# Attention and mlp layers of a hybrid block merged into two blocks without barriers between the layers

**Profile.** One profiled execution on the slowest core, in us unless ns is written; L12 is line 12 of the kernel. 1 busy time (PEld: TensorE's weight loads), 2 busy tenths in 40 slices (PEclk: granted clock), 3 DMA queues, 4 the chain that ended last, 5 costly groups with the idle time before them and its releaser, 6 DMA issues. The chain is left out here.

```text
span 4054.0 us, 88278 instructions
## 1 busy us (share of the span) xinstructions
PE 3375.0 (83%) x32970; PEld 2561.1 (63%) x32970; DVE 2647.1 (65%) x5645; ACT 2097.6 (52%) x4823; POOL 1983.6 (49%) x1880
## 2 busy tenths in 40 slices
PE   4888888888888888976997689977897699769987
PEld 3777777777777777843665456644665466446664
DVE  5566666666666666455775467765998577547764
ACT  3566556665555555513665156632443466426661
POOL 3456556666556556423664156632122566326651
PEclk9689999999999999888999899987999899889998
DMA  4111111111111111022121312132121211222113
GB/s 117 23 23 24 24 23 24 24 23 24 23 24 24 23 24 22 10 70 74 44 51 34 97 41 51 41 92 61 46 54 46 67 44 49 67 58 49 46 38 92
DMA packets 407718, 181.45 MB, mean 45 GB/s; under 512 B 236832, under 2 KB 382464, under 8 KB 404736
## 3 DMA queue, kind: packets, MB, share of 16 engines
q1 hardware_dynamic: 407296, 175.80, 18.0%
HBM read 93.12 MB, written 40.12 MB: 33 GB/s over the span
## 5 line engine op out<-in xcount | busy, mean ns | idle before, releaser
L1695 POOL TENSOR_TENSOR delta_cv<-delta_cv,delta_last_tap 96x256 f32<-96x256 f32 (+1 forms) x448 | 379.2, 846 | 577.1 <-DVE delta_cv L2116 575.8
L2116 DVE SCALAR_TENSOR_TENSOR delta_cv<-delta_ps,delta_conv_qk,delta_cv 96x256 f32<-96x256 f32 x512 | 245.3, 479 | 236.1 <-ACT delta_last_tap L1977 225.4
L273 POOL TENSOR_TENSOR ga_rn<-ga_clip,ga_minus_half 128x16 f32<-128x16 f32 x64 | 186.4, 2912 | 264.3 <-DVE ga_clip L521 264.3
L273 POOL TENSOR_TENSOR fa_rn<-fa_clip,fa_minus_half 128x16 f32<-128x16 f32 x64 | 186.3, 2911 | 262.8 <-DVE fa_clip L521 262.8
L2116 DVE SCALAR_TENSOR_TENSOR delta_cv<-delta_ps,delta_conv_v,delta_cv 128x256 f32<-128x256 f32 x384 | 184.9, 481 | 195.6 <-ACT delta_last_tap L1977 187.7
L468 ACT ACTIVATE ga_pr<-ga_ps,ga_nb,ga_rn 128x128 f32<-128x128 f32 x512 | 185.9, 469 | 146.0 <-DVE ga_nb L537 146.0
L468 ACT ACTIVATE fa_pr<-fa_ps,fa_nb,fa_rn 128x128 f32<-128x128 f32 x512 | 185.9, 469 | 144.7 <-DVE fa_nb L537 144.7
L1976 ACT ACTIVATE delta_cv<-delta_ps,delta_conv_qk 96x256 f32<-96x256 f32 x256 | 121.4, 474 | 253.6 <-PE delta_ps L1802 197.5
L1747 PE MATMUL delta_ps<-delta_state,delta_qk 96*128 96x192 f32 x1024 | 197.6, 337 | 0.0
L1976 ACT ACTIVATE delta_cv<-delta_ps,delta_conv_v 128x256 f32<-128x256 f32 x192 | 91.0, 474 | 201.7 <-PE delta_ps L1809 118.9
L1747 PEld LDWEIGHTS delta_ps<-delta_state,delta_qk 96*128 96x128 f32 x1024 | 168.3, 193 | 11.6 <-issue 8.2
(11 more groups left out here) (369 smaller groups left out, 10558.2 us busy)
## 6 DMA issues: line engine op xcount, KB each, us to landing
fa_vm<-fa_v SPq DMA_DIRECT2D x128, 130.0 KB, 2.3
ga_vm<-ga_v SPq DMA_DIRECT2D x128, 130.0 KB, 2.3
delta_gd<-delta_dram_row SPq DMA_DIRECT2D x16, 1024.0 KB, 4.7
window_vm<-window_v SPq DMA_DIRECT2D x64, 128.0 KB, 2.3
delta_dram_inv<-delta_sub SPq DMA_DIRECT2D x16, 256.0 KB, 2.1
fa_h<-y SPq DMA_DIRECT2D x32, 128.0 KB, 2.7
fa_x<-y SPq DMA_DIRECT2D x16, 256.0 KB, 3.1
y<-fa_y SPq DMA_DIRECT2D x16, 256.0 KB, 2.3
```

Source lines behind the costliest of these rows:

```text
L273: pool.tensor_tensor(rn[:, u % 2], clip[:, u % 2], minus_half[:], ALU.pow).then_inc(rn_sb.sem, 1)
L1695: pool.tensor_tensor(cv[0:M, t % 3], cv[0:M, t % 3], last_tap[0:M, t % 3], ALU.add).then_inc(summed.sem, 1)
L2116: dve.scalar_tensor_tensor(out=cv[0:M, t % 3], in0=ps[0:M, conv_bank(t), j:j + U], scalar=wts[:, j:j + 1], in1=cv[0:M, t % 3], op0=ALU.mul ...
```

**Starting point.**

| quantity | value |
|---|---|
| time, median of 3 | 4051.83 us |
| profiled execution, its time / its span | 4055.78 us / 4054.0 us |
| mean granted TensorE clock | 0.924 |
| PE busy | 3375.0 us (83% of the span) |
| DVE, ACT, POOL busy | 2647.1, 2097.6, 1983.6 us |
| instructions | 88278 |
| DMA | 181.45 MB, 407718 packets |

**Computes.**

```python
x = x + delta_layer(layernorm(x))    # gated delta rule attention, then rmsnorm and a silu-gated mlp
x = x + ffn(layernorm(x))            # two layers, below
x = x + window_attn(layernorm(x))    # 16 heads of 8, window 64
x = x + ffn(layernorm(x))            # the same weights again

def ffn(x):                          # 2 layers; 8 heads of 64, window 64, hidden 341
    for l in range(2):
        h = shift_token(x)           # upper 64 channels from the token before
        q, k, v = split(h @ wqkv[l])
        q, k = rotary_xpos(l2norm(q) * q_scale[l], l2norm(k) * k_scale[l])
        x = x + local_attention(q, k, v) @ wo[l]
        h = layernorm(shift_token(x)) * ln_g[l] + ln_b[l]
        a, g = split(h @ w1[l] + b1[l])
        x = x + (a * gelu(g)) @ w2[l] + b2[l]
```

**Change tried.** The mlp after the delta attention and the two layers of the first `ffn` (five stages) become one block, and the two layers of the second `ffn` (four stages) another. Stages of a kind share buffers and semaphores, whose counts run on from stage to stage (`Counts`, `before` in `Mark`). The mlp's rows `x`, `h` and `more` lie in rings of 4 groups in place of 8 buffers. A stage reads rows of the one before when the store of those rows has landed (`rows_ready`). The first steps of the next stage are put into the instruction streams of the last steps of the one before: its loads, its first moments, norms and turns, the scaling of the table, and its first projections or gate and up products. The attention's rotation adds in place (`rot = rot_c`), the constants are loaded once in each block, and the memsets of `kt`, `vm` and `v` are made once in each block. `u` counts tiles, `i` steps, `g` groups.

```diff
+class Counts:
+    def __init__(self, ph):
+        self.ph = ph
+        self.sems = {}
+        self.done = {}
+    def mark(self, name, per, tiles):
+        if name not in self.sems:
+            self.sems[name] = self.ph.semaphore(name)
+        before = self.done.get(name, 0)
+        self.done[name] = before + per * tiles
+        return Mark(self.sems[name], per, before)
...
+def local_attention(counts, buffers, shared, ps, first, l, src, src_ready, dst, w, c):
...
+    rot = rot_c
...
+    def rows_ready(eng, j):
+        y_out[j % 2].need(eng, j // 2)
+    def load_h(sp, j):
+        row = row_of(j)
+        ht_ps.need(sp, j - 2)
+        if src_ready is not None:
+            if j > 0:
+                src_ready(sp, j - 1)
+            src_ready(sp, j)
+        sp.dma_start(h[:, j % 2, :, 0:D // 2], tiles(src[row:row + G, 0:D // 2])).then_inc(h_in[j % 2].sem, 16)
+        sp.dma_start(h[:, j % 2, :, D // 2:D], tiles(src[row - 1:row - 1 + G, D // 2:D])).then_inc(h_in[j % 2].sem, 16)
+    def load_x(sp, j):
+        row = row_of(j)
+        y_sb.need(sp, GT * (j - 2) + GT - 1)
+        if src_ready is not None:
+            src_ready(sp, j)
+        sp.dma_start(x[:, j % 2], tiles(src[row:row + G, :])).then_inc(x_in[j % 2].sem, 16)
+    def sync_start(sp):
+        load_h(sp, 0)
+        load_h(sp, 1)
+        load_x(sp, 0)
...
+            if i == TILES - 11:
+                after.sync_head(sp)
...
+    def tensor_turn(pe):
+        pe.wait_ge(consts_loaded, CONSTS)
+        transpose_h(pe, 0)
+    def tensor_start(pe):
+        pe.wait_ge(*wts_loaded.upto(0))
+        project_qk(pe, 0)
+        project_v(pe, 0)
...
+        for i in STEPS:
+            u = i + AHEAD
+            if i == TILES - 1:
+                turned.need(pe, TILES - 1)
+                q_sq.need(pe, TILES - 1)
+                after.tensor_turn(pe)
+            if 0 < u < TILES:
+                project_qk(pe, u)
+            if within(i):
+                transpose_p(i, 0)
+            if 0 < u < TILES:
+                project_v(pe, u)
+            if within(i + 1):
+                transpose_q(i + 1)
+            if within(i):
+                transpose_p(i, 1)
+            if within(i + 1):
+                transpose_k(i + 1)
+            if within(i - 1):
+                transpose_o(i - 1)
+            if within(i + 1):
+                scores(i + 1)
+            if i % GT == 1 and i // GT + 1 < GROUPS:
+                transpose_h(pe, i // GT + 1)
+            if i == TILES - 1:
+                after.tensor_first(pe)
+            if within(i - 1):
+                project_out(i - 1)
+            if within(i):
+                attend(i, 0)
+                attend(i, 1)
+            if i == TILES - 1:
+                after.tensor_second(pe)
...
+            if i == TILES - 1:
+                after.scalar_first(act)
...
+    def turn(dve, u, r):
+        if r == 1:
+            dve.wait_ge(*qk_ps.upto(u))
+            rot_sb.need(dve, u - 2)
+            qt_ps.need(dve, u - 2)
...
+    def vector_prepare(dve):
+        if first:
+            dve.wait_ge(consts_loaded, CONSTS)
+            dve.wait_ge(*mask_loaded.upto(0))
+            dve.tensor_copy(identb[:], ident[:]).then_inc(ready.sem, 1)
+            dve.tensor_copy(maskb[:], mask[:]).then_inc(ready.sem, 1)
+        dve.wait_ge(*wts_loaded.upto(0))
+        for r in range(4):
+            dve.tensor_tensor(table[:, r], table[:, r], scales[:, r, :].unsqueeze(1).to_broadcast([P, NT, DH]),
+                              ALU.mult).then_inc(scaled.sem, 1)
+    def vector_start(dve):
+        dve.wait_ge(*scaled.upto(0))
+        turn(dve, 0, 1)
+        turn(dve, 0, 0)
+        squared_norms(dve, 0)
...
+            if i == TILES - 1:
+                after.vector_turned(dve)
...
+            if i in (TILES - 6, TILES - 5):
+                after.vector_moments(dve, i - (TILES - 6))
+            if i == TILES - 2:
+                after.vector_norms(dve)
...
+    def turn_bank(g):
+        return 6 if g else 0
...
+    def sync_head(sp):
+        pair_ps.need(sp, -1)
+        prod_sb.need(sp, -1)
+        load_h(sp, 0)
+        for out, in_ in up_gate_loads:
+            sp.dma_start(out, in_).then_inc(up_gate_loaded.sem, 16)
+        load_h(sp, 1)
+        load_h(sp, 2)
+        down_ps.need(sp, -1)
+        for out, in_ in down_loads:
+            sp.dma_start(out, in_).then_inc(down_loaded.sem, 16)
+        load_x(sp, 0)
+        load_h(sp, 3)
+        load_x(sp, 1)
...
+        for g in range(N + 2):
+            if g == 1 and ahead is not None:
+                ahead.sync_weights(sp)
+            if 0 < g and g + 3 < N:
+                load_h(sp, g + 3)
+            if g >= 2:
+                store(g - 2)
+            if g >= 3 and norm_to is not None:
+                store_normed(g - 3)
+            if 2 <= g + 1 < N:
+                load_x(sp, g + 1)
+            if g == N - 2 and ahead is not None:
+                ahead.sync_start(sp)
...
+        root_of_result(N - 2)
+        if ahead is not None:
+            ahead.gpsimd_start(pool)
+        root_of_result(N - 1)
...
+        for g in range(N):
+            for i in range(NC):
+                if i == 2 and g + 1 < N:
+                    turn(pe, g + 1)
+                if g > 0 or i >= 2:
+                    if i == 0:
+                        pe.wait_ge(*ht_sb.upto(g))
+                    former, j = pair_before(g, i)
+                    if former >= 0:
+                        pe.wait_ge(*prod_sb.upto(former, j + 1))
+                    up_gate(pe, g, i)
+            if g == N - 1 and ahead is not None:
+                ahead.tensor_turn(pe)
+            if g == 1:
+                pe.wait_ge(*down_loaded.upto(0))
+                if before is not None:
+                    before.result_read(pe)
+            if g > 0:
+                down(g - 1)
+        if ahead is not None:
+            pe.wait_ge(*prod_sb.upto(N - 1, 1 if NC == PAIRS else NC))
+            ahead.tensor_start(pe)
+        down(N - 1)
...
+            if g == N - 3 and ahead is not None:
+                ahead.vector_prepare(dve)
+        norm_result(N - 3)
+        result(N - 2)
+        if ahead is not None:
+            ahead.vector_start(dve)
+        result(N - 1)
+        norm_result(N - 2)
+        norm_result(N - 1)
+    st.rows_ready, st.result_read = rows_ready, result_read
...
         @block.tensor
         def _(pe):
...
+            if led is not None:
+                led.tensor_turn(pe)
+                led.tensor_first(pe)
+                led.tensor_second(pe)
+                led.tensor(pe, None, a0)
+            else:
+                a0.tensor_turn(pe)
+                a0.tensor_start(pe)
+            a0.tensor(pe, led, m0)
+            m0.tensor(pe, a0, a1)
+            a1.tensor(pe, m0, m1)
+            m1.tensor(pe, a1, None)
 
...
-def ffn_block(nc, name, y0, y1, w, c, dst, skip, norm_to):
-    HID = w["w2"].shape[0] // DEPTH
-    for l in range(DEPTH):
-        last = l == DEPTH - 1
-        local_attention(nc, f"{name}a{l}", y0, y1, l, w, c)
-        gated_mlp(nc, f"{name}m{l}", y1, dst if last else (y0, scratch_row), c, HID, ACT.Gelu, True, 1e-5,
...
     delta_attention(nc, "delta", x, y0, a, c)
-    gated_mlp(nc, "mlp", y0, (x1, scratch_row), c, a["Wup"].shape[1], ACT.Silu, False, 1e-6, w_up=a["Wup"], w_gate=a["Wgate"],
-              w_down=lambda r, m: a["Wdown"][r:r + m, :], norm_w=a["norm2_w"], skip=(x, token_row), norm_to=(y0, scratch_row))
-    ffn_block(nc, "f", y0, y1, f, c, (x2, scratch_row), (x1, scratch_row), (y0, scratch_row))
+    lead = dict(dst=(x1, scratch_row), hidden=a["Wup"].shape[1], func=ACT.Silu, layernorm=False, eps=1e-6, w_up=a["Wup"],
+                w_gate=a["Wgate"], w_down=lambda r, n: a["Wdown"][r:r + n, :], norm_w=a["norm2_w"], skip=(x, token_row),
+                norm_to=(y0, scratch_row))
+    ffn_layers(nc, "f", y0, y1, f, c, (x2, scratch_row), (x1, scratch_row), (y0, scratch_row), lead)
     window_attention(nc, "window", y0, x2, x3, y1, b, c)
-    ffn_block(nc, "g", y1, y0, f, c, (out, token_row), (x3, scratch_row), None)
+    ffn_layers(nc, "g", y1, y0, f, c, (out, token_row), (x3, scratch_row), None)
```

More of the change, by code:

```diff
@@ L581, in window_attention @@
+        sem, count = self.upto(tile, k)
+        if count > 0:
+            eng.wait_ge(sem, count)
 def window_attention(nc, name, src, x_in, dst, norm_to, w, c):
@@ L2314, in gated_mlp, with mark @@
-    step = ph.semaphore("step")
+    (up_w, gate_w, down_w, scale, shift, up_b, gate_b, x, h, more, y, stats, mv, ms, rstd, hn, ht, gate, prod, y_stats, y_mv,
+     y_var, y_rstd, step, steps) = buffers
+    ident, minus_half, consts_loaded, CONSTS = shared
+    st = Stage()
+    def mark(n, per=1, tiles=N):
+        return counts.mark("m_" + n, per, tiles)
+    up_gate_loads = [(gate_w[:, 0:hidden], w_gate), (up_w[:, 0:hidden], w_up), (scale[:], norm_w)]
+    down_loads = []
+    for i, (a, m) in enumerate(chunks):
+        if biased:
```

(277 more changed lines are left out.)

1186 lines of the change are left out of this document (476 added, 710 removed).

**Outcome.** The edit saved 3.9% of the run time.

The kernel took 3893.18 us (median of 4 executions, 3887.55 to 3896.01) against 4051.11 us before (median of 4; the first three of them gave 4051.83): a ratio of 0.9607, 95% interval 0.959 to 0.9623. The profiled execution of after has a span of 3885.8 us.

A forecast was written before the change was run, and what follows sets the result against it. The prediction took TensorE as the limit inside attention layers, with savings only at the seams: four into an mlp (80 us) and three into an attention layer (75 us). 4052 - 155 = 3897 us, range 3868 to 3928.

The forecast's parts named there:

- The steady stretches: Inside the attention layers: TensorE, busy 92 of 100 us at full clock, keeps its work, so their time stays.
- A seam into an mlp: Passage from an attention layer to an mlp, four times: about 20 us saved each, 80 in all.
- The 19 us of wait and 2 to 3 us at low clock: TensorE's losses counted at each passage from an attention layer into an mlp, before 2 us were taken off.
- the drain of the last tile: End of an attention layer before an mlp: 2 us taken off the saving at each passage.
- A seam into an attention layer: Passage from an mlp, three times: 22 to 26 us wait, some 3 us low clock; 25 us saved each, 75 together.
- the empty slice at 2320 us: Taken as another passage with TensorE empty, DMA engines full or nearly so and the clock at 0.50.
- The pipeline's filling: Start of an attention layer: tile 0 must still pass VectorE, GpSimd and softmax; TensorE at 3.57 us of 5.
- The loads in the one in-order queue: Next stage's 24 or so loads stand between copies of v and might delay later attention tiles; thought unlikely.
- the rival: Loads delay 124 later attention tiles by 1.5 us each, giving about 4080 us; 3% chance of slower.
- The sum, 155 us: Saving over all seven passages inside the two new blocks, 80 plus 75 us, taking 4052 to 3897 us.

**Why the prediction was right.**

The main cause: the next stage's loads and first steps no longer wait for the end of the last stage. A seam is the passage from one stage to the next; the seven of them inside the two new blocks gave 176 us. Early loads were worth 85 us by the medians (3943.9 us with loads early and steps late, 4028.7 us with both late) and 76 us at the seams, early steps 51 us (3943.9 against 3893.2; 54 at the seams). A meeting of all engines at each seam, put back into the kernel with both late, cost 9 us (4037.3 against 4028.7; 11 at the seams). The other 35 us lie in what the old boundary had besides.

- *The steady stretches keep their time, as TensorE is the limit and its work is the same.* Right within 0.3% for the four attention layers (1235.9 us before, 1239.6 after, from the first to the last softmax) and right for three ffn mlps (53.03 us from the second group in both). Wrong for the two mlps that store a normed result: they lost 6.7 and 7.9 us. This step looked at TensorE alone. The change also moved one instruction in GpSimd's stream, the root (power -1/2 of the variance) of the normed result, behind the next group's root; VectorE then waited 2.1 us in each of three groups of either mlp, and its scaling ran into GpSimd's addition. With that order alone put back both mlps took their old time.
- *A seam into an mlp gives 20 us, 80 in all.* Measured 22.05, 22.4, 21.9 and 21.8 us, 88.2 in all. The 19 us of wait and 2 to 3 us at low clock come to this without the 2 us that were taken off for the drain of the last tile. They seem not to have been due: in the trace of after the first gate and up products of the mlp run between the attention layer's last products.
- *A seam into an attention layer gives 25 us, 75 in all.* Measured 29.1, 28.8 and 30.3 us, 88.2 in all. This term was under-sized by 13 us in all. Its sum held the wait and the low clock and not the work behind the wait, although the prediction itself moved the first projection into the mlp: before, TensorE started the first transpose at 2330.7 us, behind its wait of 21.9 us, and the first square of the projected tile came 5.3 us later. The two make 27.2 of the 28.8 us gained there. All of that now lies among the mlp's last products. The square starts 4.8 us behind the mlp's last gate, where it started 33.6 us behind it (2335.96 against 2302.35). The prediction also read the empty slice at 2320 us as another seam; it is the seam of the 21.9 us, and only the slice at 1865 us shows another.
- *The pipeline's filling (the first tile's way to its softmax) stays.* Right: from the first square to the first softmax it takes 16.9 and 16.8 us (2335.96 to 2352.83 before, 2250.37 to 2267.18 after), and the clock still drops to 0.53 in it.
- *The loads in the one in-order queue could hold up the copies of v.* They did not: the copies land in 2.3 us in both (median; the slowest in 4.6 us, 4.0 before), and no engine waited for one. The attention layers are 0.9 us longer each, 3.6 us in all, where the rival spoke of 1.5 us for each tile, and the loads are not the cause: with loads early and first steps late the layers took 1235.8 us, as before. What costs it is the next stage's first steps, which run among the last tiles.
- *The sum, 155 us.* From the first gate (the mlp's activation on ScalarE) of the first mlp to the end the two profiled executions differ by 154.8 us, and the medians by 157.9. That is so close by luck, because two errors met: the seams gave 176 us, 21 more than forecast, and 15 us went to the roots' order, 4 to the attention layers and 3 to the borders of the blocks. The medians hold the delta attention besides, whose last activation started between 1723.5 and 1739.4 us in six profiled executions of the same code.

The extra 2.8 us at the end of each merged block (from the last gate on 13.67 us before and 16.44 after for the last, 43.43 and 46.19 to the window attention's first softmax for the other) may be the clearing of the larger set of semaphores; no run took that apart. Nor did a run divide the 35 us of the old boundary into its own barrier instructions, clearing, second loads and memsets; the meeting that was put back is one semaphore on which five engines wait, and not the old barrier.

**What to carry to other kernels.**

In this kernel a meeting of all engines between stages was the small part (11 of 176 us); what cost was that loads, table preparation and first steps began only behind it (130 us). Issue the next stage's loads first, which is the larger half and needs little reordering, and then move its first steps into the last ones. When streams are woven together, check each in-order engine for an instruction that has come to stand behind one with a later input, in the stages that were not meant to change.

**What the runs showed of the hardware.**

A VectorE scaling of 128x128 from SBUF to SBUF waits while a GpSimd addition of 128x512 runs: four scalings took 2.05 us beside the addition in the changed kernel and 1.10 us alone. The first of the four took 1.28 us in place of 0.33 and ended 0.08 us behind the addition; the other three kept their time, and so did the addition (1.26 us). With the roots' order put back, the one group whose scaling started with the addition (2651.36 and 2651.32 us) took 2.08 us, the others 1.10 to 1.12. The Trainium skill, "SBUF — State Buffer", section "SBUF: two separate sides", says that VectorE and GpSimd share a pair of ports, and that between a VectorE instruction in a two-port mode and a GpSimd instruction the one that starts first holds the pair until it ends, so that the other blocks. The trace agrees in that the scaling ended only with the addition; no run here shows the mode in which it ran.

With all loads late, the DMA engines were full for 5 us at the seam into the second attention layer (share 1.01, 385 GB/s) while TensorE had nothing to do. The Trainium skill, "DMA: Bandwidth & Descriptors", section "Anatomy of one DMA — SWDGE (gpsimd) path", gives a DMA issued from GpSimd a fixed part of about 2.0 us. Here SyncE issues them, and at the seam into the first ffn mlp the 128 KB loads of rows took 2.8 us to land in the kernel before, so a chain that starts with a load pays this at each seam unless the load goes ahead.

The same code of the delta attention ended 16 us apart in six profiled executions. A change of 14 us behind it showed when the marks of two traces were compared (14.6 us in two mlps, with the seams the same to 0.1 us), while the medians of four and five timed executions moved by 5 us.
